# A conv and mixture-of-experts block: up biases split during the convolution, gates turned behind the expert stage, the activation's table loaded ahead of the tiles

**Trace summary.** One profiled execution on the slowest core, in us unless ns is written; L12 is line 12 of the kernel. 1 busy time (PEld: TensorE's weight loads), 2 busy tenths in 40 slices (PEclk: granted clock), 3 DMA queues, 4 the chain that ended last, 5 costly groups with the idle time before them and its releaser, 6 DMA issues.

```text
span 252.2 us, 5302 instructions
## 1 busy us (share of the span) xinstructions
PE 200.3 (79%) x1744; PEld 166.8 (66%) x1744; DVE 170.1 (67%) x524; ACT 119.7 (47%) x255; POOL 145.1 (58%) x150
## 2 busy tenths in 40 slices
PE   0299999999999989696758469069999799998461
PEld 0244978999999889674425333049889799996120
DVE  2979947382059541878878688705898799997463
ACT  2365067031500270426475657066888688884000
POOL 3059999779999630000667777600756567767150
PEclk9999999999999999889655758657999999999655
DMA  6900004252002002071011115145788877751463
GB/s 159 356 16 0 3 10 177 70 195 75 0 3 83 0 4 74 1 259 77 32 54 42 53 55 137 55 148 177 258 276 279 281 253 259 266 197 52 163 232 127
DMA packets 21258, 31.25 MB, mean 124 GB/s; under 512 B 3432, under 2 KB 10864, under 8 KB 21104
## 3 DMA queue, kind: packets, MB, share of 16 engines
q1 hardware_dynamic: 18096, 24.12, 28.7%
q0 software_dynamic: 2272, 4.69, 5.7%
q10 hardware_dynamic: 864, 2.10, 2.2%
HBM read 13.92 MB, written 6.73 MB: 82 GB/s over the span
## 4 chain that ended last, share of the span: by engine, by line
DVE 23%; PE 18%; POOL 17%; SPq 11%; issue 11%; DMA 10%; ACT 6%; ACTq 0%; DVEq 0%; POOLq 0%
POOL ar_t L332 15%; PE ps L1077 11%; SPq L391 5%; DVE ar_t L984 4%; SPq L386 4%; DMA bandf<-in_band 3%; DVE ar_t L997 3%; DMA ar_qf<-rank_rows 3%; ACT ar_t L607 2%; DMA xs<-expert_rows 2%; DVE w1p L972 2%; SPq L379 2%; PE ps L1104 2%; DVE ar_ln L754 2%; PE ps L1117 1%
## 5 line engine op out<-in xcount | busy, mean ns | idle before, releaser
L332 POOL TENSOR_TENSOR ar_t<-bandf,pwt 128x640 f32<-128x640 f32 (+1 forms) x56 | 60.3, 1118 | 13.2 <-DVE ar_ln L720 13.2
L479 POOL DMA_INDIRECT rank_rows<-ar_t,xs x39 | 38.7, 993 | 32.9 <-DVE ar_t L997 32.3
L1077 PEld LDWEIGHTS ps<-ar_x,ar_t 128*128 128x128 f32 x480 | 54.4, 190 | 1.7 <-issue 1.3
L1077 PE MATMUL ps<-ar_x,ar_t 128*128 128x128 f32 (+2 forms) x480 | 55.2, 274 | 0.2 <-POOL ar_t L332 0.2
L474 POOL DMA_INDIRECT expert_rows<-ar_t,rt x32 | 31.5, 983 | 37.0 <-DVE ar_t L917 28.5
L1030 PE MATMUL ps<-ar_ln 128*128 128x128 f16 x468 | 33.7, 224 | 1.3 <-ACT ar_ln L496 1.3
L1285 PE MATMUL ps<-w2p,ar_t 128*128 x156 | 32.1, 273 | 0.9 <-DVE ar_t L997 0.9
L1030 PEld LDWEIGHTS ps<-ar_ln 128*128 128x128 f16 x468 | 29.0, 101 | 1.5 <-ACT ar_ln L496 1.5
L744 DVE STREAM_TRANSPOSE ar_ln<-ps 128x512 f32<-128x512 f32 x12 | 8.6, 713 | 29.1 <-PE ps L1077 28.9
L986 DVE SCALAR_TENSOR_TENSOR ar_t<-ar_t 128x512 f16<-128x512 f32 x39 | 27.0, 693 | 1.3
L496 ACT ACTIVATE kvt<-ps 128x512 f32<-128x512 f32 x16 | 8.7, 597 | 38.3 <-PE ps L1092 29.3
(11 more groups left out here) (147 smaller groups left out, 342.7 us busy)
## 6 DMA issues: line engine op xcount, KB each, us to landing
ar_ln<-w1p SPq DMA_DIRECT2D x39, 256.0 KB
xs<-expert_rows SPq DMA_DIRECT2D x39, 65.0 KB, 2.3
wst<-in_w SPq DMA_DIRECT2D x8, 256.0 KB, 3.5
ar_ln<-in_w SPq DMA_DIRECT2D x4, 512.0 KB, 5.5
bandf<-in_band SPq DMA_DIRECT2D x3, 640.0 KB, 8.2
ar_ln<-in_x_tok SPq DMA_DIRECT2D x4, 256.0 KB, 4.3
ar_u<-in_x_ch ACTq DMA_DIRECT2D x1, 1024.0 KB, 4.8
ar_qf<-rank_rows SPq DMA_DIRECT2D x4, 256.0 KB, 4.4
```

Source lines behind the costliest of these rows:

```text
L332: ins = engine.tensor_tensor(out[:, o, g0:g1], band, w.unsqueeze(2).unsqueeze(3).broadcast_to(shape), ALU.mult)
L479: pool.indirect_dma_start(back_d, bass.IndirectOffsetOnAxis(ap=xs[t % XS][:, C + 1:C + 2].bitcast(U32), axis=0), yy[u], None).then_inc(s_y ...
L1077: ins = mm_(out[:, :, y0:y1], th[h % 2][:, at:at + P], xpv[ty][:, :, g, y0 + dy:y1 + dy], start=dy == 2, stop=dy == 1)
```

**Old kernel.**

- time, median of 3 (lowest, highest): 253.76 us (253.57, 253.83)
- profiled execution: time, span: 253.97 us, 252.2 us
- mean granted TensorE clock: 0.878
- PE busy: 200.3 us (79%)
- DVE busy: 170.1 us (67%)
- POOL busy: 145.1 us (58%)
- ACT busy: 119.7 us (47%)
- last convolution turn on DVE (L754): ends at 106.6 us
- first and last row scatter (L474): 120.74 and 161.89 us
- first row load of the expert stage (L386): 164.88 us
- first up product (L1030): 170.45 us
- first bias product behind the stage (L1317): 231.76 us

**Reference program.**

```python
x = x + conv_attention(channel_norm(x))          # t: the 2048 tokens of x
def ffn(x, W_g, w1, b1, w2, b2):                 # x: layer-normed tokens
    probs = softmax(x @ W_g)                     # 8 experts
    top_w, top_idx = top_k(probs, 2)
    h = einsum('bsh,ehf->bsef', x, w1) + b1      # 128 -> 512 for each expert
    h = gelu(h)
    expert_out = einsum('bsef,efh->bseh', h, w2) + b2
    sel = take_along_axis(expert_out, top_idx)   # two experts of each token
    return einsum('bskh,bsk->bsh', sel, top_w)
t = t + ffn(token_norm(t), ...)
```

**Change tried.** Five edits. The three operations on the up biases move from the routing of the first chunk to the convolution, behind `back1(5)`. The 16 transposes of the gates on TensorE, and the four copies of them on ScalarE, move from ahead of the first tile to behind the last one; with them go other banks for the turned gates and for the bias product. The small activation that loads the Gelu table now follows the last copy of the up weights, as the gate copies ahead of it are gone. The weights of the first tile are loaded before the rows of the second. The transposes of the results wait for the additions that empty their new banks.

```diff
-        G_BANK = [5, 6, 7, 3]
+        G_BANK = [4, 5, 0, 1]
...
             load_rows(0)
-            load_rows(1)
             sp.wait_ge(s_w1b, 16)
             load_weights(0)
+            load_rows(1)
             load_rows(2)
...
                 copy(w1v[:, n, 0], ps[n]).then_inc(s_w1h, 1)
-            for c in range(CH):
-                act.wait_ge(s_gt, c + 1)
-                copy(gT[0:E, c * CN:(c + 1) * CN], ps[G_BANK[c]][0:E, :]).then_inc(s_gtc, 1)
 
             copy(ypart[0][:, 0:1], const("iota")[:, 0:1], UN, ACT.Gelu)
...
             over_tiles(act, step)
+            for c in range(CH):
+                act.wait_ge(s_gt, c + 1)
+                copy(gT[0:E, c * CN:(c + 1) * CN], ps[G_BANK[c]][0:E, :]).then_inc(s_gtc, 1)
             load_results(nc.scalar, 1)
...
             back1(5)
 
+            dve.wait_ge(s_bias, 32)
+            b1, bh, bl = bf[0:E, 0:F], bhl[0:E, 0:F], bhl[0:E, F:2 * F]
+            link(v.tensor_scalar(b1, b1, S, None, ALU.mult))
+            link(v.tensor_copy(bh, b1))
+            v.tensor_tensor(bl, b1, bh, ALU.subtract).then_inc(s_sel, 1)
...
                 if c == 0:
                     norm1(3)
-                    dve.wait_ge(s_bias, 32)
-                    b1, bh, bl = bf[0:E, 0:F], bhl[0:E, 0:F], bhl[0:E, F:2 * F]
-                    link(v.tensor_scalar(b1, b1, S, None, ALU.mult))
-                    link(v.tensor_copy(bh, b1))
-                    v.tensor_tensor(bl, b1, bh, ALU.subtract).then_inc(s_sel, 1)
...
-                v.scalar_tensor_tensor(x2[:, a], ps[c], 1 / UN, x2[:, a], ALU.mult, ALU.add).then_inc(s_x2b, 1)
+                v.scalar_tensor_tensor(x2[:, a], ps[2 + c], 1 / UN, x2[:, a], ALU.mult, ALU.add).then_inc(s_x2b, 1)
...
             pe.wait_ge(s_w1l, E)
-            pe.wait_ge(s_gg, 1)
-            for c in range(CH):
-                for i in range(CT):
-                    ins = nc.tensor.transpose(ps[G_BANK[c]][0:E, i * P:(i + 1) * P], ggv[0][:, c * CT + i], ident)
-                ins.then_inc(s_gt, 1)
             for t in range(XB):
                 x_transpose(t)
...
             over_tiles(pe, step)
 
+            pe.wait_ge(s_gg, 1)
             pe.wait_ge(s_ge1, TILES)
             for c in range(CH):
+                for i in range(CT):
+                    ins = nc.tensor.transpose(ps[G_BANK[c]][0:E, i * P:(i + 1) * P], ggv[0][:, c * CT + i], ident)
+                ins.then_inc(s_gt, 1)
+            for c in range(CH):
                 pe.wait_ge(s_gtc, c + 1)
-                mm_(ps[c], bf[0:E, F:F + C], gT[0:E, c * CN:(c + 1) * CN], start=True, stop=True).then_inc(s_b2m, 1)
+                mm_(ps[2 + c], bf[0:E, F:F + C], gT[0:E, c * CN:(c + 1) * CN], start=True, stop=True).then_inc(s_b2m, 1)
 
             for c in range(PC):
-                if c < CH:
-                    pe.wait_ge(s_x2b, c + 1)
+                if 2 <= c < 2 + CH:
+                    pe.wait_ge(s_x2b, c - 1)
                 pe.wait_ge(s_ysum[c % 2], c // 2 + 1)
```

**Outcome.** The kernel now needs 0.9% less time.

| | before | after |
|---|---|---|
| median (lowest, highest), 20 runs each | 253.80 us (251.51, 256.90) | 251.75 us (249.04, 253.99) |
| ratio to before, with its 95% interval | | 0.991 (0.9884 to 0.9935) |
| span of the profiled execution | 252.2 us | 250.0 us |
| last row scatter (L474) starts | 161.89 | 160.31 |
| first row load (L386) issued | 164.88 | 163.30 |

The kernel became about 2.1 us faster by the medians, 2.3 us by the ratio (1.6 to 2.9 us by its interval).

What follows compares the result with a forecast made beforehand. The prediction took the routing chain up to the last scatter, then the transfers in the expert stage, as the bound: 253.76 less 1.2 us gives about 252.5 us, range 251.5 to 253.6.

Steps and rivals of the forecast that it cites:

- the main term: Routing stage: moving the three bias operations out brings the last scatter and the row loads forward by 1.2 us.
- the operations are free in the convolution: Convolution: VectorE idles 6.47 us at the new place, so the three bias operations cost nothing there.
- What comes back of 1.57 us: Routing, second chunk: of VectorE's 1.57 us, about 1.3 us returns at TensorE and 1.2 us in GpSimd's queue.
- an earlier first tile brings next to nothing: Expert stage: the first tile may start another 1 us earlier, but that is lost again; only 1.2 us survives.
- the transfers: Expert stage: transfers pace the first half, TensorE still waiting 1.43 us for rows; only what moves them survives.
- a few tenths: Behind the stage: a loss of this size at the result rows fits into VectorE's later pauses for them.
- The forecast of 238.3 us: Behind the stage: with 3.57 us more of transposes, bias products and VectorE's four additions end near 238.3 instead of 236.6.
- The feared way to the slower side: Behind the stage: TensorE's clock halves, transposes and bias products take 7 us each, about 255.5 us; slower had chance 0.08.

**Why the prediction was right, and where it was not.**

**The range and the direction held; the main term was too small.** The prediction gave 252.5 us, a gain of 1.2 us out of the routing. The median is 251.75 us, 2.05 us below before (2.3 us by the ratio of 0.991). Moving the three operations on the up biases out of the routing is the cause: that edit alone took the kernel to 0.9899 of the time before, the whole change to 0.9889, and all the rest without it to 0.9993.

**That the operations are free in the convolution: right.** They take 3.8 us there instead of 1.6 us, beside GpSimd's band products, but VectorE had idled 6.47 us at that place and still idles 2.82 us. The first row scatter stands at 120.62 us, against 120.74 before. The Trainium skill, VectorE: DVE Perf Modes, in its section on two Vector instructions with no wait between them, names a second read interface of the SBUF that VectorE shares with GpSimd. Longer durations beside GpSimd would fit that, though no run here took GpSimd's work away.

**What comes back of 1.57 us: mis-sized.** The prediction took 1.3 us, since TensorE had only 1.00 us of slack before the second chunk's prefix product, and 1.2 us for GpSimd's queue. The last scatter moved 1.58 us, from 161.89 to 160.31, and so did the first row load, from 164.88 to 163.30. The pause gave what the prediction took, 1.21 us, and the first scatter came 0.12 us earlier. What it left out is that the scatters themselves took 0.25 us less: the two that had run beside the three operations took 1.03 and 1.12 us before and 0.96 us after, and a kernel with the operations left in the routing showed the 1.03 and 1.12 us again. From the first scatter to the last it is 41.15 and 41.18 us in the two traces with the operations in the routing, and 39.65 to 39.84 us in the seven without them. TensorE's slack of 1.00 us was no limit for this. In the first trace of the whole change its small products were quicker (the gate logits 0.96 us instead of 1.63; the granted clock from 122 to 124 us was 0.82 instead of 0.56), and the prefix product moved 1.67 us. In a second trace of the same kernel they were not, the prefix moved only 0.95 us, and the last scatter started at 160.24 all the same.

**That an earlier first tile brings next to nothing: right, but for another reason than "the transfers", so in part by luck.** The first up product came 2.81 us earlier and the stage ended 1.63 us earlier, 0.05 us more than the row loads had moved. So close a fit is chance: in a second trace of the same kernel the stage ended 0.93 us earlier than before, and with only the bias operations moved 0.1 us earlier. With the gates and the table moved but the bias split left, the first up product came 1.8 us earlier and the time stayed at 0.9993 (0.9958 to 1.0029). The prediction named the transfers as the pace. Half the bytes of the weight loads cut the main queue's share in the stage from 59.1% to 39.4%, with no gain in time by the ratios, taken on another chip (0.9961 against 0.9889, and 0.9938 against 0.9899 with the gates ahead). TensorE's waits for rows did not shrink clearly: 2.9 us against 2.7 and 1.3 us in two traces of the whole change, and 1.0 us against 1.8 us with the gates ahead. What the traces point to is SyncE's issuing: 1.30 us for the two loads of a tile plus a long issue now and then made 1.44 to 1.50 us in six traces and 1.55 us in a seventh, TensorE's tile takes 1.44 us, and SyncE never waited for a buffer. With one weight load for two tiles, the same bytes, those waits fell from 1.8 us to 0.5 us, and SyncE waited 4.8 us for buffers. The time went from 0.9899 to 0.9849 of before, but the intervals overlap (0.986 to 0.9938 and 0.9809 to 0.9889), so this pace is well supported by the traces and not yet proved by the times. By it a row load comes when SyncE gets to it, and that moves with SyncE's start only.

**What else takes the head start is only in part known.** With one weight load for two tiles, turning the gates behind the stage again brought nothing (0.9853 against 0.9849). In these traces the early tiles ran longer at half clock: the third up product took 1.49 us against 0.94 us, and 1.05 us was gone by the fourth tile. That is one trace of each, and the clock differs as much between two traces of the same kernel: with the whole change it was 1.00 from 172 to 174 us in the one and 0.50 in the other. No run forced it.

**Behind the stage: no loss, where the prediction allowed a few tenths.** It priced the 16 gate transposes at the 3.57 us that they took ahead of the first tile, when the granted clock was 0.50. Behind the stage they took 1.91 us, at a granted clock of 1.00. VectorE's additions ended at 236.39 us, and before the change at 236.63. The forecast of 238.3 us was added up wrongly as well: 236.6 less 1.2 plus 3.57 is 239.0 us, and 238.3 is where the bias products would end. The feared way to the slower side, a fall of the clock there, did not come: it was 0.99 from 232 to 236 us. That way had priced the transposes at 7 us, twice what they had taken at half clock already. The margin is not always wide: with half the bytes and the gates behind the bias products took 4.50 us at a clock of 0.90, and VectorE waited only 0.36 us for the first result rows behind its last addition.

**The rest of the measured gain.** In the two traces 1.63 us come from the stage's end and 0.57 us from the final loads. The time between the first and the third sum of the two ranks was 4.42 us before and 3.72 us after, but 2.86 to 4.59 us in other kernels that share that code, so these 0.57 us are not put down to the change. Why the medians gained 2.1 us where the last scatter moved by 1.6 us is open; the interval of the gain begins at 1.6 us.

**What to carry to other kernels.**

Before a wait is put down to bandwidth, lay the issue times of the issuing engine beside the pace of the consumer: an engine that issues without ever waiting for a buffer may be the pace. Here fewer, larger transfers took most of the waits away, and smaller ones did not clearly do so. The Trainium skill, DMA: Bandwidth & Descriptors, section Rules for kernel authors, says that spreading DMAs over engines does not add bandwidth and only saves the sequencer's issue time. Here the issue time is what seems to be short, though no run tried a second issuer. A small operation is worth moving out of a serial chain whenever another place has idle time, even if it takes twice as long there; a head start of one engine is worth only what its feeder can follow.

**What the runs showed of the hardware.**

- Issuing a tile's two loads with addresses from registers took SyncE 1.30 us when neither was long. One issue in some ten took 0.8 to 2.2 us instead of 0.4 or 0.5, in every kernel with two loads for each tile, with 256 KB as with 128 KB weight loads. What makes them long is open.
- VectorE's three small operations (8x512) took 0.75, 1.38 and 1.64 us beside GpSimd's products (the first 0.67 to 0.98 us over the traces), and 0.48, 0.42 and 0.68 us beside its scatters.
- GpSimd's scatter of 128 rows mostly took 0.96 us; the first of all took 1.22 us in every trace, one further scatter 1.17 to 1.20 us, and those beside VectorE's three operations up to 1.12 us.
- The same 16 transposes took 3.57 us at a granted clock of 0.50 and 1.91 us at a granted clock of 1.00.
- From 172 to 174 us the granted clock was 1.00 in one trace of the whole change and 0.50 in the other.
